# GpSimd's order at the two ends of a graph kernel's feed-forward loop, and an early Gelu table load

## The edit

In the first step, GpSimd's inverse deviation of the GAT's second graph (`gat_inverse_deviation(1)`) stands ahead of the loop instead of behind the second `g_lo`. In the last step, now written out behind the loop, GpSimd begins with two pieces of `g_lo`, then takes the inverse deviation that step 4 still owes; the rows of h stand behind pieces 5 and 7 instead of ahead of piece 0, and the inverse deviation for graph 0's final norm stands behind piece 4 instead of piece 3. ScalarE runs one Gelu over a single column ahead of the loop, which loads the Gelu table there.

```diff
-            for q in range(STEPS):
-                more = q + 1 < STEPS
+            gat_inverse_deviation(1)
+            for q in range(STEPS - 1):
                 if q:
                     inverse_deviation(1, second_half, q_var2, 2 * q, q_rstd2)
-                if not more:
-                    residual_h(q, 0)
-                    residual_h(q, 1)
                 for c in range(HALF):
                     gelu_lo(q, c)
-                    if q == 0 and c == 1:
-                        gat_inverse_deviation(1)
                 if q and layer(q - 1) < L - 1:
 
                     pool.wait_ge(q_shift, 2 * (q + 1) + 2)
                     next_x(q - 1, 0)
                     next_x(q - 1, 1)
-                if more:
-                    residual_h(q, 0)
-                    residual_h(q, 1)
-                else:
-                    inverse_deviation(2, all_nodes, q_var3, 2, q_rstd3)
+                residual_h(q, 0)
+                residual_h(q, 1)
                 gelu_lo(q, HALF)
                 split_lo(late_pieces(q))
...
                 gelu_lo(q, HALF + 3)
                 inverse_deviation(1, first_half, q_var2, 2 * q + 1, q_rstd2)
+
+
+            q = STEPS - 1
+            gelu_lo(q, 0)
+            gelu_lo(q, 1)
+            inverse_deviation(1, second_half, q_var2, 2 * q, q_rstd2)
+            gelu_lo(q, 2)
+            gelu_lo(q, 3)
+            gelu_lo(q, 4)
+            inverse_deviation(2, all_nodes, q_var3, 2, q_rstd3)
+            gelu_lo(q, 5)
+            residual_h(q, 0)
+            gelu_lo(q, 6)
+            gelu_lo(q, 7)
+            residual_h(q, 1)
+            inverse_deviation(1, first_half, q_var2, 2 * q + 1, q_rstd2)
             inverse_deviation(2, first_half, q_var3, 2 * B - 1, q_rstd3)
             inverse_deviation(1, second_half, q_var2, 2 * STEPS, q_rstd2)
             inverse_deviation(2, second_half, q_var3, 2 * B, q_rstd3)
@@ -1316,6 +1322,7 @@
 
 
             act.wait_ge(q_small, 16 * SMALL)
+            load_table(ACT.Gelu)
             for q in range(STEPS):
                 more = q + 1 < STEPS
                 early = range(HALF if q else HALF + 1)
```

More of the change, by code:

```diff
@@ L583, in _ @@
                     next_x(q - 1, 1)
-                if more:
-                    residual_h(q, 0)
-                    residual_h(q, 1)
-                else:
-                    inverse_deviation(2, all_nodes, q_var3, 2, q_rstd3)
+                residual_h(q, 0)
+                residual_h(q, 1)
                 gelu_lo(q, HALF)
                 split_lo(late_pieces(q))
-                if more:
-                    inverse_deviation(0, first_half, q_var1, 2 * q + 3, q_rstd1)
+                inverse_deviation(0, first_half, q_var1, 2 * q + 3, q_rstd1)
                 for c in range(HALF + 1, HALF + 3):
                     gelu_lo(q, c)
-                if more:
-                    inverse_deviation(0, second_half, q_var1, 2 * q + 4, q_rstd1)
+                inverse_deviation(0, second_half, q_var1, 2 * q + 4, q_rstd1)
                 gelu_lo(q, HALF + 3)
                 inverse_deviation(1, first_half, q_var2, 2 * q + 1, q_rstd2)
+            q = STEPS - 1
[12 more added lines that the diff above has]
+            inverse_deviation(1, first_half, q_var2, 2 * q + 1, q_rstd2)
             inverse_deviation(2, first_half, q_var3, 2 * B - 1, q_rstd3)
```

## The program it belongs to

```python
# per graph: x is 512 nodes x 256 features, adj is 512 x 512
def gat_layer(x, mask, W, a_src, a_dst, bias, concat):
    ...
    e = jax.nn.leaky_relu(asrc[:, :, None, :] + adst[:, None, :, :], NEG_SLOPE)
    e = jnp.where(mask[..., None], e, NEG_INF)
    attn = jax.nn.softmax(e, axis=1)
    out = jnp.einsum('bsdh,bshf->bdhf', attn, xl)
    ...
x = _layernorm(x + gat(adj, x))            # two layers, 4 heads and 1 head

for l in range(3):                         # the second network, on the x above
    scores = leaky(si + sj + attn_b[l], 0.2)
    attn = jax.nn.softmax(jnp.where(mask, scores, -jnp.inf), axis=-1)
    agg = jnp.einsum('bij,bjd->bid', attn, x)
    h = layernorm(x + agg, g1[l], beta1[l])
    ff = jax.nn.gelu(h @ W1[l] + b1[l], approximate=False) @ W2[l] + b2[l]
    x = layernorm(h + ff, g2[l], beta2[l])
x = _layernorm(x_before + x)
```

## Where the time went without the edit

| what | value |
|---|---|
| median of 3 runs | 368.36 us (368.14 to 376.44) |
| the profiled execution | 368.6 us, its span 366.9 us on the slowest core (cores 360.4 to 366.9) |
| busy share | PE 87%, DVE 63%, ACT 63%, POOL 53% |
| chain that ended last | PE 28%, DVE 20%, POOL 17%, issue 7%, ACT 7% |
| one `g_lo` on GpSimd (L512) | 1288 ns |
| last step on GpSimd | inverse deviation from 328.08 us, rows of h from 328.75 to 334.96 us, first `g_lo` from 334.92 us |
| last step on TensorE | last matmul before its wait from 327.75 us, second products end at 355.3 us |
| granted clock of PE | tenths by 40 slices: 9 nearly all through, 5 in the slice from 330.2 to 339.4 us |

### One profiled run, no edit

How to read it: one execution, slowest core, us unless ns; L and a number is a source line. 1 busy time by engine, 2 the same in 40 slices (tenths; PEclk the granted TensorE clock), 3 DMA queues, 4 the chain that set the end, 5 groups by cost and what they waited for, 6 DMA issues and landing times.

```text
span 366.9 us, 5488 instructions; the slowest of 8 cores (360.4 to 366.9 us)
## 1 busy us (share of the span) xinstructions
PE 319.7 (87%) x1812; PEld 256.7 (70%) x1812; DVE 229.7 (63%) x690; ACT 232.6 (63%) x454; POOL 194.8 (53%) x184
## 2 busy tenths in 40 slices
PE   7869799888898799868999999999999999973970
PEld 6334344554656689757999898989888988973860
DVE  1578984998579556291695279248905891692156
ACT  1299767877936774768469657954994697532410
POOL 1033632338065800672556956793699469639532
PEclk9989999999999699999999999999999999995995
DMA  6939962117140100000100010010000000000101
GB/s 182 266 97 175 263 225 57 57 31 167 34 109 8 58 3 0 2 0 7 53 0 2 4 55 1 3 57 2 0 2 1 2 0 3 1 1 2 57 0 57
DMA packets 10572, 18.72 MB, mean 51 GB/s; under 512 B 1840, under 2 KB 3760, under 8 KB 10544
## 3 DMA queue, kind: packets, MB, share of 16 engines
q1 hardware_dynamic: 10544, 18.38, 18.7%
HBM read 17.33 MB, written 1.05 MB: 50 GB/s over the span
## 4 chain that ended last, share of the span: by engine, by line
PE 28%; DVE 20%; POOL 17%; issue 7%; ACT 7%; POOLq 0%; DVEq 0%; ACTq 0%
POOL x_state L523 5%; POOL x_state L526 5%; PE ps_c L1572 4%; DVE scrap L801 4%; POOL g_lo L512 4%; PE ps_d L1527 4%; PE ps_d L1449 3%; PE ps_d L1572 3%; PE ps_a L1553 2%; DVE wt_a L826 2%; PE ps_c L1527 2%; DVE scrap L740 2%; POOL w_lo L508 2%; DVE stats_q L840 2%; PE ps_c L1470 2%
## 5 line engine op out<-in xcount | busy, mean ns | idle before, releaser
L512 POOL TENSOR_TENSOR g_lo<-elu_t,g_hi 128x512 fp32r<-128x512 f32 x48 | 60.8, 1288 | 18.6 <-ACT elu_t L1207 18.6
L1207 ACT ACTIVATE g_hi<-ps_a,ffb 128x512 fp32r<-128x512 f32 x36 | 25.3, 703 | 38.4 <-PE ps_a L1558 38.4
L517 POOL TENSOR_TENSOR rstd_q<-var_q,half 128x2 f32<-128x2 f32 (+1 forms) x27 | 19.8, 735 | 54.0 <-DVE var_q L847 54.0
L1553 PE MATMUL ps_a<-h_hi,w_hi 128*128 128x256 f32 (+1 forms) x96 | 34.0, 365 | 1.3 <-ACT elu_t L1207 1.3
L492 POOL TENSOR_SCALAR wt_bc<-wt_bc,inv 128x512 f32<-128x512 f32 x20 | 15.1, 777 | 33.7 <-DVE inv L691 33.7
L1553 PE MATMUL ps_a<-h_hi,w_lo 128*128 128x256 f32 (+1 forms) x96 | 32.0, 344 | 0.0
L1207 ACT ACTIVATE elu_t<-ps_a,ffb 128x512 f32<-128x512 f32 x36 | 25.1, 697 | 5.3 <-POOL g_lo L512 5.3
L1572 PE MATMUL ps_d<-w_hi,g_lo 128*128 128x256 f32 x96 | 19.8, 288 | 8.5 <-POOL g_lo L512 8.1
L1558 PE MATMUL ps_a<-h_lo,w_hi 128*128 128x256 f32 (+1 forms) x96 | 25.1, 343 | 0.0
L492 POOL TENSOR_SCALAR wt_a<-wt_a,inv 128x512 f32<-128x512 f32 x12 | 8.5, 722 | 29.8 <-DVE inv L687 19.0
L508 POOL TENSOR_TENSOR w_lo<-w_stage,w_hi 128x512 fp32r<-128x512 f32 x16 | 21.3, 1360 | 2.2 <-DVE shift_q L834 2.2
(11 more groups left out here) (197 smaller groups left out, 978.0 us busy)
## 6 DMA issues: line engine op xcount, KB each, us to landing
w_stage<-in_ff_w SPq DMA_DIRECT2D x16, 256.0 KB, 7.2
w_stage<-in_adjT SPq DMA_DIRECT2D x8, 256.0 KB, 8.1
adj_in<-in_adj SPq DMA_DIRECT2D x8, 256.0 KB, 3.7
adj_in<-in_ff_w SPq DMA_DIRECT2D x8, 256.0 KB, 2.7
xT<-in_xT SPq DMA_DIRECT2D x2, 512.0 KB, 5.7
wg<-in_gat_w SPq DMA_DIRECT2D x2, 512.0 KB, 6.8
x<-in_x SPq DMA_DIRECT2D x2, 512.0 KB, 11.2
out<-x SPq DMA_DIRECT2D x4, 256.0 KB, 2.2
```

What stands on the lines that cost most here:

```text
L512: nc.gpsimd.tensor_tensor(g_lo[:, c, :], whole[:, c % 2, :], g_hi[:, c, :].bitcast(F32), ALU.subtract).then_inc(q_glo, 1)
L517: nc.gpsimd.tensor_tensor(rstd[:, which, cols], var[:, which, cols], half[:, cols], ALU.pow)\
L1207: nc.scalar.activation(out, ff_bank(c), ACT.Gelu, bias=ffb[:, l * FB + c:l * FB + c + 1]).then_inc(q_gelu, 1)
L1553: nc.tensor.matmul(out, w1(w, l, k, c), h_hi[:, k, nodes], start=(k == 0 and w is w_hi), stop=False)
```

## On the chip

New time over old: 0.963, so faster.

The kernel after takes 355.13 us (median) against 368.36 us, ratio 0.963 with a 95% interval of 0.954 to 0.972: 13.2 us less. The ratios here compare undisturbed executions alone, since in some executions the cores of a die have a lower granted clock and the time is some per cent longer (384.2 us in one of five after). The spans of the profiled executions are 354.0 us after (its slowest core, number 7; the other seven 349.4 to 350.5) and 366.9 us before.

A forecast was written before the change was run, and what follows sets the result against it. The prediction took TensorE and its suppliers to bound the kernel in turn, through GpSimd at the head of the last step. Last step 10.0 us and first step 3.6 us off 368.4 gave 354.8 us, range 352.3 to 358.8.

The forecast's parts named there:

- TensorE's wait of 8.1 us in the last step goes: Head of the last step: GpSimd begins g_lo 0 as soon as ScalarE's copy is written; nearly all of TensorE's 8.1 us goes.
- The idle time's second cost, the clock: Last step, matmuls behind TensorE's wait: without the gap, 4.6 us at the lower clock shrink to about 2.4, another 2.2 us.
- Rows of h between the Gelu pieces cost 0 to 0.5 us: Last step: h rows move into GpSimd's 1.5 us gaps between Gelu pieces, at 2.6 us a pair; 0 to 0.5 us lost.
- The first step gives 3.6 us: First step: earlier inverse deviation and Gelu table load save 3.6 us in the sum; later steps should keep the shift.
- The step that failed is the last one: First step's attention chain: TensorE no longer waits for the key row's dots; gain 3.4 us, up to 4.1.
- The first term: Last step's total in the forecast sum: 10.0 us less.
- the second: First step's total in the forecast sum: 3.6 us less.
- The forecast way to end slower: Last step: h rows keep TensorE's clock lower through 17 us of products, some 17 us more, kernel 371.8 us; no separate chance.

## Afterwards

### Why the prediction was right, and the one term that was too large

**The main cause.** Nearly all of the 13.2 us (368.36 to 355.13 us, ratio 0.963) was lost before at the two ends of the feed-forward loop, by the place of GpSimd's work in its own queue; 1.35 us of it was ScalarE's load of the Gelu table on the path. The last step became 10.2 us shorter and the first 2.9 us, by stages cut at the same operations; everything between differs by 0.05 us. With only the last step changed the kernel took 356.18 us, with only the first step changed 363.73 us, beside 366.26 us for the kernel before timed with them.

**TensorE's wait of 8.1 us in the last step goes: right.** The prediction said that GpSimd stood in front of the first g_lo (the low part of a Gelu piece, which TensorE multiplies) with a wait for VectorE's variance and then 6.2 us of h rows, while the Gelu output lay ready. After the change TensorE does not wait there at all. The runs add how the wait was made up. With only the inverse deviation that step 4 owes put back in front, TensorE waited 1.94 us; with only the rows put back, 1.73 us; with both, 8.1 us. The costs do not add, because the deviation's wait (GpSimd idle 4.73 us for it) kept the rows from running in that idle time. GpSimd's queue was blocked by its first waiting operation, though the inputs of the rows (put in front of the wait, they ran at once) and, from 325.97 us, of the first g_lo lay ready.

**The idle time's second cost, the clock: right in size.** Before, the first matmuls behind the wait ran at half the clock (granted 0.50 from 331 to 340 us), a cost that I put at 2.2 us. The first fourteen took 4.43 us before and 2.35 us after, at a granted clock of 1.00, so 2.1 us; and the last step's stage fell by 10.2 us where the wait was 8.1 us, which leaves 2.1 us too. The Trainium skill, in "TensorE: Matmul & The Clock Gate", section "What's actually happening", says that the throttled state is the default and activity releases it; the trace of the kernel before agrees: 0.50 of 2.4 GHz behind TensorE's idle 8.1 us, and 1.00 again from 341 us on, after it had worked since 336.24 us. This cost is not fixed: before, the stage was 31.5 to 32.7 us on different cores with the same wait, 1.5 to 2.7 us more than the wait explains, so the 2.2 us taken from one core was near the middle by luck.

**Rows of h between the Gelu pieces cost 0 to 0.5 us: right.** TensorE waits 0.32 us at the last piece after, 0.15 us before, on the slowest core of each. The second pair of rows ends just as the variance is ready, and the end behind the last step is 14.41 us against 14.35 us.

**The first step gives 3.6 us: too large, it gave 2.9 us.** The step that failed is the last one: that the attention chain passes on the 3.4 to 4.1 us by which TensorE and VectorE come earlier. They do come earlier: the key row starts 7.06 us after the GAT variance on the slowest core after, against 10.68 us on the slowest core before, 3.6 us. But VectorE's two small operations that give the shifts for ScalarE's exponents now fall into the time in which GpSimd works on rows of h and the g_lo behind them. They took 0.85 and 1.20 us instead of 0.16 us each, and the exponents waited 1.32 us for them. With GpSimd's rows held back until those two are done, they took 0.17 and 0.16 us again and the first step shortened by another 1.4 us, to 31.53 us, 4.3 us less than before. So the collision cost 1.4 us, while the miss was 0.7: without it the step would have given more than forecast, also because the attention's first masked reduction on VectorE now begins 1.3 us behind the start of the key row's matmuls and not 1.9 us (slowest cores), as VectorE has scaled x before it. The Trainium skill, in "SBUF — State Buffer", section "Who interferes with whom", says that a VectorE instruction with two SBUF inputs contends with a GpSimd instruction that reads SBUF, that they share a port pair as an exclusive lock, and that the order of issue decides which of them waits. The traces agree: VectorE's operations ended 0.02 to 0.03 us behind GpSimd's, and ran at full speed when GpSimd was held off.

**The parts of the first step.** The early table load alone shortened it by 1.35 us (the load is 1.28 us), with no difference in the time that can be told from noise (ratio 0.998, 0.994 to 1.002); the rest, 1.57 us, is what the earlier inverse deviation adds, less what the collision took; this is a difference of two kernels, as its move was not run alone.

**The sum** was 368.4 - 10.0 - 3.6 = 354.8 us; by the stages it is 10.2 and 2.9 us. The first term was 0.2 us too small and the second 0.7 us too large. That the total came within 0.4 us of the measured 355.13 us is partly luck: the two misses have opposite signs, and the interval of the ratio alone is 3 us to either side.

**The forecast way to end slower** (TensorE held at its lower clock through the last step) did not come: the granted clock is 1.00 from 318 to 345 us on the slowest core.

### What to carry to other kernels

Look in each in-order queue for an operation that waits in front of work whose inputs lie ready, above all at the first and last pass of a loop, where the order that suits the middle passes has no reason left; and price what stands behind the wait too, since two harmless operations in series (1.9 and 1.7 us alone) can cost 8.1 us. When a change moves an engine's work earlier, check which of its small operations on the critical chain now run beside another engine's long ones on SBUF: two operations of 0.16 us became 2 us. Where a time can't tell (a ratio of 0.998 within 0.004), stages cut at the same operations on every core can.

### What the runs showed of the hardware

With the owed inverse deviation put back in front of the last step, a TensorE wait of 1.94 us, the same on all cores, was followed by the lower clock level on some cores and not on others: the last step's stage was 23.9 us on four cores and 25.4 to 25.5 us on the other four. In the kernel before, the wait of 2.1 us ahead of the key row (the first matmuls of the first step's attention) was followed by it on five of eight cores. The key row's eight matmuls took 1.16 us on core 4 (slowest core), and on core 1:

```profile
155.56 2.07 PE L1492 MATMUL ps_b<-ident,col 128*128 128x128 f32 x8 [2.09 <-DVE scrap L740]
```

The granted clock of core 1 is 0.66 from 154 to 159 us, that of core 4 is 1.00. So even a short wait may cost more than its length, and the cost differs from core to core. Why the clock falls on one core and not on another after the same wait, these runs leave open. How much of it reaches the kernel's time depends on which core is slowest: in the profiled execution with the 1.94 us wait that was a core with the cheap case (stage 23.9 us, span 355.5 us), which was late already at the GAT variance, at 146.6 us beside 141.6 to 143.7 on the others.

In some runs all four cores of a die had a third granted clock, 0.81, for a while: with only the last step changed, four cores had it in their last step, which took 22.5 to 22.6 us where the other four took 21.9 us.
